# A conv/attention block, a linear-attention block and a routed expert stage on one core: expert stage joined with its combination, constants loaded earlier, router of the second stage moved one step later

## What was changed

In stage b, for all steps but the last, the transposes of ZU, their split and the router's product are taken from the end of step `it` and put into step `it + 1`, with their own buffers and signals; both halves of the second MLP product then follow each other. Six constant and weight transfers of stage c are issued in stage b, into buffers kept outside its reused memory. At the start of c the shared weights and first tokens are split, and the first gate and up products run, before the choices are ranked; the 1.5 MB transfer of the tokens HN is issued after the first tiles. The residual and the shared result are loaded in quarters by POOL's queue, one quarter per routed step, rather than in two whole transfers by SyncE. The combination moves into the same block, into memory of WG.

```diff
@@ layer1_attention, sync / vector / tensor
+                if it: store_logits(it - 1)          # ahead of the stores of U and ZU
+                load_early(sp)                       # after stage b's own weights
 def step(it):   # vector
         normalize(Y, u, my_ok)
         low_parts(it, 1, u)
+        if u == 0 and it:
+            for k in range(2):
+                low_parts(it - 1, 3, k)
 ...
+    if it:
+        router(it - 1)                              # before the K evictions
 ...
-    for u in range(2):
-        low_parts(it, 3, u)
-    lg_ps.wait(dve, it, 1)
-    ...
+    if last: (low_parts of both halves, then router(it))
 def step(it):   # tensor
-    for u in range(2):
-        transposes(it, 1, u)
-        split(it, 1, u)
-        queries(it, u)
+    transposes(it, 1, 0)
+    if it:
+        for u in range(2):
+            transposes(it - 1, 3, u)
+    split(it, 1, 0)
+    queries(it, 0)
+    transposes(it, 1, 1)
+    if it:
+        split(it - 1, 3, 0)
+    split(it, 1, 1)
+    queries(it, 1)
+    if it:
+        logits(it - 1)
     keys(it, 0)
 ...
         for p in range(MT):
             hidden(it + 1, 1, p)
-        second(it + 1, 0)
-    for u in range(2):
-        transposes(it, 3, u)
-    (router product of step it)
-    if more:
-        second(it + 1, 1)
+        for u in range(2):
+            second(it + 1, u)
+    else: (transposes(it, 3, u), logits(it))
@@ experts, sync
-                    sp.dma_start(HN[:, :, :], XSd[0:NTT * P, :]...).then_inc(hn_in, 16)
-                    (ident, tri, iota, choice, rawg, rawd of the shared expert)
                     prime(sp, signals)
                     load_tiles(0)
+                    sp.dma_start(HN[:, :, :], XSd[0:NTT * P, :]...).then_inc(hn_in, 16)
                     load_weights(0)
 ...
-                    sp.dma_start(X3[:, :, :], X3d...).then_inc(x3_in, 16)
-                    for s in range(2):
-                        y_out[s].wait_abs(sp, 16 * SHARED)
-                    sp.dma_start(SH[:, :, :], YSd...).then_inc(sh_in, 16)
                     with sp.Fori(SHARED, STEPS - 2) as it:
                         load_tiles(it + 2)
                     for s in range(2):
                         y_out[s].wait_abs(sp, 16 * STEPS)
+                    (gathers into YK and stores of the sums, as in the block that is gone)
@@ experts, gpsimd, in the loop over routed steps
-                        q = (it - SHARED - 6) // 2
+                        q, ready = it - SHARED, it - SHARED - NQ - 2
+                        if q < NQ:
+                            pool.dma_start(X3[:, part, :], ...).then_inc(x3_in, 16)
+                            (wait for all shared stores)
+                            pool.dma_start(SH[:, part, :], ...).then_inc(sh_in, 16)
+                        if 0 <= ready < NQ: (the sum of that quarter, after all eight transfers)
@@ experts, vector
+                    split_low(0, E)
+                    for s in range(2):
+                        low_tokens(0, s)
                     dve.wait_ge(lg_in, 16)
                     (top two, counts)
-                    split_low(0, E)
-                    (low_tokens(0, s))
@@ experts, tensor
+                    pe.wait_ge(padded, 1)
+                    pe.wait_ge(w_lo, 3)
+                    for s in range(2):
+                        gate_up(0, s, E)
 ...
+                    rank_choices()
                     pe.wait_ge(pos_ok, 1)
```

More of the change, by code:

```diff
@@ L1407, in layer1_attention @@
         mu_ok = sig("moments_u_ok", 2)
-        t_ps = sig("t_ps", 6)
-        x_hi = sig("x_hi", 12)
-        x_lo = sig("x_lo", 12)
+        t_ps = sig("t_ps", 4)
+        x_hi = sig("x_hi", 8)
+        x_lo = sig("x_lo", 8)
+        t3_ps = sig("t3_ps", 2)
+        x3_hi = sig("x3_hi", 4)
+        x3_lo = sig("x3_lo", 4)
         m1_ps = sig("m1_ps", MT)
@@ L1447, in turned @@
         def turned(n, u):
-            b = ((4, 5), (0, 1), (6, 7), (5, 0))[n][u]
+            b = ((4, 5), (0, 1), (6, 7), (5, 6))[n][u]
             return PS[:, b, 0:TOK], PS[0:C2, b, TOK:2 * TOK]
@@ L1501, in step @@
                         load_tokens(it + 1)
+                    if it:
+                        store_logits(it - 1)
                     u_ok.wait(sp, it, 2)
@@ L1507, in step, with store_logits @@
                         .then_inc(z_out.sem, 16)
+                def store_logits(it):
                     lg_ok.wait(sp, it, 1)
@@ L1597, in high_parts @@
                         t0_ps.wait(act, it, u + 1)
+                    elif n == 3:
+                        t3_ps.wait(act, it, u + 1)
                     else:
                         t_ps.wait(act, it, 2 * (n - 1) + u + 1)
-                    (h, _, x), done = (xin, x_hi) if n else (xin0, x0_hi)
+                    (h, _, x), done = ((xin0, x0_hi), (xin, x_hi), (xin, x_hi), (xin0, x3_hi))[n]
                     for dst, src in zip((h[:, tokens(u)], x[0:C2, tokens(u)]), turned(n, u)):
@@ L1619, in step @@
                     more = it + 1 < NIT
-                    for u in range(2):
-                        apply(it, 1, u)
-                        high_parts(it, 1, u)
+                    apply(it, 1, 0)
+                    high_parts(it, 1, 0)
+                    if it:
+                        for u in range(2):
+                            high_parts(it - 1, 3, u)
+                    apply(it, 1, 1)
+                    high_parts(it, 1, 1)
                     if more:
@@ L1632, in step @@
                         apply(it, 3, u)
-                    for u in range(2):
-                        high_parts(it, 3, u)
+                    if not more:
+                        for u in range(2):
+                            high_parts(it, 3, u)
                 apply(0, 0, 0)
@@ L1645, in low_parts @@
                 def low_parts(it, n, u):
-                    (h, l, x), high_ok, done = (xin, x_hi, x_lo) if n else (xin0, x0_hi, x0_lo)
+                    (h, l, x), high_ok, done = ((xin0, x0_hi, x0_lo), (xin, x_hi, x_lo), (xin, x_hi, x_lo), (xin0, x3_hi, x3_lo))[n]
                     high, split = turned(n, u)
-                    high_ok.wait(dve, it, 4 * max(n - 1, 0) + 2 * u + 2)
+                    high_ok.wait(dve, it, (0, 0, 4, 0)[n] + 2 * u + 2)
                     dve.tensor_tensor(l[:, tokens(u)], high, h[:, tokens(u)].bitcast(F32), ALU.subtract).then_inc(done.sem, 1)
@@ L1664, in first, with router @@
                     dve.scalar_tensor_tensor(shift0[:, :], mv0[:, :, 0], -1.0, rs0[:, :], ALU.mult, ALU.mult).then_inc(m0_ok.sem, 1)
+                def router(it):
+                    lg_ps.wait(dve, it, 1)
+                    lg_out.wait(dve, it, 0)
+                    dve.tensor_tensor(lg[:, :, :], LOGITS.rearrange("p (t e) -> p t e", e=E), bc(RBIAS, 1, NT), ALU.add)\
+                        .then_inc(lg_ok.sem, 1)
                 def step(it):
@@ L1726, in step @@
                         normalize(U, u, mu_ok)
-                    for u in range(2):
-                        low_parts(it, 3, u)
-                    lg_ps.wait(dve, it, 1)
-                    lg_out.wait(dve, it, 0)
-                    dve.tensor_tensor(lg[:, :, :], LOGITS.rearrange("p (t e) -> p t e", e=E), bc(RBIAS, 1, NT), ALU.add)\
-                        .then_inc(lg_ok.sem, 1)
+                    if last:
+                        for u in range(2):
+                            low_parts(it, 3, u)
+                        router(it)
                 for w in (W1, WQ, WK, WP, WR):
@@ L1813, in split @@
                 def split(it, n, u):
-                    if n:
+                    if n == 3:
+                        x3_lo.wait(pe, it, 2 * u + 2)
+                    elif n:
                         x_lo.wait(pe, it, 4 * (n - 1) + 2 * u + 2)
@@ L1817, in split, with by_tokens @@
                         x0_lo.wait(pe, it, 2 * u + 2)
-                def by_tokens(out, w, u, j, cols, more=False):
-                    return product(nc, out, w, xin, cols, slice((2 * u + j) * P, (2 * u + j + 1) * P), swap=True, more=more)
+                def by_tokens(out, w, u, j, cols, more=False, x=xin):
+                    return product(nc, out, w, x, cols, slice((2 * u + j) * P, (2 * u + j + 1) * P), swap=True, more=more)
                 def queries(it, u):
@@ L1842, in keys @@
                             k_rd.wait(pe, it, n - 3)
+                            if n == 3:
+                                lg_ok.wait(pe, it, 0)
                             width = 384 if c < 2 else C
@@ L1872, in second, with logits @@
                     ins.then_inc(m2_ps.sem, 1)
+                def logits(it):
+                    lg_ok.wait(pe, it, 0)
+                    for u in range(2):
+                        split(it, 3, u)
+                        for j in range(2):
+                            ins = by_tokens(LOGITS[:, (2 * u + j) * E:(2 * u + j + 1) * E], WR, u, j, slice(0, E), x=xin0)
+                    ins.then_inc(lg_ps.sem, 1)
                 def step(it):
```

(119 more changed lines are left out.)

25 lines of the change are left out of this document (7 added, 18 removed).

## What the kernel has to compute

```python
x = _L0_conv_ref(x, ...)            # windowed attention, then x + MLP(layernorm(x)) with GELU
t = _to_tokens(x)
t = t + _L1_attn_ref(_ln_t(t), ...) # linear attention: relu(q P) (relu(k P)^T v) / normalizer, projection
h = _ln_t(t)
shared_out = (silu(h @ Wg_s) * (h @ Wu_s)) @ Wd_s
logits = h @ W_router + expert_bias
top_vals, top_idx = top_k(logits, 2); rw = softmax(top_vals)
routed_out = sum_k rw[:, k] * ((silu(h @ Wg_r[e_k]) * (h @ Wu_r[e_k])) @ Wd_r[e_k])
out = t + shared_out + routed_out
```

## Where the time went without the edit

| | before |
|---|---|
| median of 3 runs | 1047.74 us |
| profiled execution, its own time | 1057.56 us |
| its span | 1055.8 us |
| PE busy | 792.2 us (75%) |
| DVE busy | 554.6 us (53%) |
| ACT busy | 395.9 us (37%) |
| POOL busy | 358.7 us (34%) |
| mean granted TensorE clock | 0.782 |

### One profiled run, no edit

One profiled execution on the slowest core, in us unless ns is written; L12 is line 12 of the kernel. 1 busy time (PEld: TensorE's weight loads), 2 busy tenths in 40 slices (PEclk: granted clock), 3 DMA queues, 4 the chain that ended last, 5 costly groups with the idle time before them and its releaser, 6 DMA issues. The chain is left out here.

```text
span 1055.8 us, 16427 instructions
## 1 busy us (share of the span) xinstructions
PE 792.2 (75%) x5202; PEld 729.3 (69%) x5203; DVE 554.6 (53%) x1441; ACT 395.9 (37%) x1005; POOL 358.7 (34%) x463
## 2 busy tenths in 40 slices
PE   4658778988787287698698789797177766999970
PEld 2547677977786247697697789696177666999960
DVE  6447569687764343625735553544364432444434
ACT  4214648686767015113114113201233432444430
POOL 7104447484657243112102102100267731233320
PEclk9656878999987558877687686785587968999995
DMA  5682551665401300001000100100455325111115
GB/s 180 217 175 93 131 137 42 163 162 140 96 2 31 111 35 16 1 1 31 16 2 16 31 2 1 31 1 30 127 180 193 120 69 153 57 55 53 56 37 179
DMA packets 58524, 83.67 MB, mean 79 GB/s; under 512 B 11720, under 2 KB 48052, under 8 KB 58464
## 3 DMA queue, kind: packets, MB, share of 16 engines
q1 hardware_dynamic: 52240, 70.95, 24.4%
q0 software_dynamic: 5504, 11.07, 3.2%
q10 hardware_dynamic: 720, 0.89, 0.3%
HBM read 48.01 MB, written 34.71 MB: 78 GB/s over the span
## 5 line engine op out<-in xcount | busy, mean ns | idle before, releaser
L1539 POOL TENSOR_TENSOR b_GLO<-b_G,b_GHI 128x256 fp32r<-128x256 f32 x48 | 34.9, 731 | 183.7 <-ACT b_GHI L1611 183.7
L475 POOL TENSOR_TENSOR a_PL<-a_PF,a_PH 98x240 fp32r<-98x240 f32 x96 | 60.1, 646 | 89.5 <-ACT a_PH L609 59.5
L179 PE MATMUL PS<-c_WG,c_XH 128*128 (+1 forms) x224 | 84.8, 379 | 4.3 <-DVE c_XS L2231 3.0
L2367 PE MATMUL PS<-c_WD,c_HH 128*128 (+1 forms) x336 | 70.4, 288 | 20.8 <-DVE c_HL L2236 20.8
L2149 POOL DMA_INDIRECT sc_routed_out<-c_Y,c_ids x40 | 38.5, 962 | 121.5 <-ACT c_Y L2194 121.2
L2243 DVE TENSOR_TENSOR c_H<-PS,c_SG 128x384 f32<-128x384 f32 x56 | 31.0, 554 | 87.4 <-PE PS L179 86.8
L2367 PEld LDWEIGHTS PS<-c_WD,c_HH 128*128 128x128 f32 x336 | 59.9, 207 | 23.3 <-DVE c_HL L2236 22.5
L179 PE MATMUL PS<-c_WG,c_XS 128*128 (+1 forms) x224 | 61.3, 357 | 0.0
L734 DVE TENSOR_TENSOR a_PL<-a_PF,a_PH 98x784 fp32r<-98x784 f32 x48 | 53.8, 1121 | 10.4 <-ACT a_PH L609 10.2
L1611 ACT ACTIVATE b_G<-PS,b_b 128x256 f32<-128x256 f32 x48 | 23.9, 497 | 89.0 <-PE PS L179 89.0
L2194 ACT ACTIVATE c_Y<-PS 128x192 f32<-128x192 f32 x56 | 18.5, 330 | 97.3 <-PE PS L2367 97.3
(11 more groups left out here) (355 smaller groups left out, 2631.9 us busy)
## 6 DMA issues: line engine op xcount, KB each, us to landing
c_rawg<-in_c_gu SPq DMA_DIRECT2D x9, 768.0 KB
a_QA<-sc_rel SPq DMA_DIRECT2D x16, 336.0 KB
c_XT<-sc_sorted SPq DMA_DIRECT2D x56, 96.0 KB, 2.2
a_QA<-sc_qk SPq DMA_DIRECT2D x16, 288.0 KB
a_KA<-sc_qk SPq DMA_DIRECT2D x16, 288.0 KB
sc_sorted<-z_zeros POOLq DMA_DIRECT2D x4, 960.0 KB, 9.7
sc_qk<-a_QKH SPq DMA_DIRECT2D x4, 768.0 KB, 4.0
sc_qk<-a_QKH SPq DMA_DIRECT2D x8, 384.0 KB, 5.6
```

The source lines that it names most:

```text
L179: ins = nc.tensor.matmul(out, a, b, start=(n == 0), stop=(n == len(terms) - 1 and not more))
L475: ins = pool.tensor_tensor(PL[0:rows, s % 2, cols], PF[0:rows, s % 2, cols], PH[0:rows, s % 2, cols].bitcast(F32), ALU.subtract)
L1539: pool.tensor_tensor(GLO[:, m, tokens(u)], G[:, k % 4, :], GHI[:, m, tokens(u)].bitcast(F32), ALU.subtract)\
L2367: ins = mm(PS[:, tile_banks(s)[0], 0:C], a[:, s, f * P:(f + 1) * P], WD[:, part, f, bass.ds(e * C, C)], start=(n == 0), stop=(n == len(ter ...
```

## Timing with the edit

The edit saved 2.8% of the run time.

The kernel after takes 1017.86 us (median; 1015.9 to 1023.14) against 1047.1 us before: a ratio of 0.972, with a 95% interval from 0.9668 to 0.9771. On a second occasion it was 1020.6 against 1050.84 us, 0.9738 (0.9699 to 0.9777). About 29 to 30 us are gone, inside the range of the prediction and 7 us more than its sum.

What follows compares the result with a forecast made beforehand. The prediction took three places to lie on the path that sets the end, work and TensorE's load otherwise unchanged: end 7, expert start 6.5, stage b 9, together 22.5 us; from 1047.7 that gives 1025 us, range 1012 to 1036.

Steps and rivals of the forecast that it cites:

- residual and shared result in quarters: Routed steps: whole transfers no longer stand ahead of the tile loads; named in the change's favour, with no figure.
- one block instead of two at the end: Last scatter to first gather: only landing and GpSimd's release stay, estimated at 3 us; about 7 us saved.
- start of the expert stage: Expert block's beginning: splits come first, ranking follows, first gated product near 766; 6.5 us saved, which shared steps should keep.
- router one step later in stage b: Three changes of step: VectorE's 7.2 us wait leaves the chain, some work returns later; 3 us net each, 9 in all.
- the risk of sharing GpSimd's queue: Four routed steps: quarters share GpSimd's queue with the scatters that release Y, which may cost a few us.
- The way to the other side: Routed steps: granted clock falls from 0.94 to 0.78, 30 us more, time 1055; slower by over 1% has chance 0.03.

## Looking back

### Why the prediction came out inside its range, and where its sum was off

The main cause of the measured outcome, 29 to 30 us less, is that waits were shortened in several places, most in the expert stage, and the largest single part is one the sum left out: 10.3 us for no longer loading residual and shared result in two whole transfers ahead of the tile loads. By the stretches of traces in which one part alone was put back:

| part | forecast | put back alone |
|---|---|---|
| residual and shared result in quarters | no figure | 10.3 us |
| one block instead of two at the end | 7 us | 7.1 us |
| start of the expert stage | 6.5 us | 6.6 us |
| router one step later in stage b | 9 us | 1.5 us (about 4 with the trace of before) |
| sum | 22.5 us | 25.5 us (28) |

The medians give 29 to 30 us, so 1 to 5 us have no part of their own. Put back alone, the parts moved the medians by only 1.6 to 5.3 us each against the second measurement of the kernel after, 15.5 us in all, with intervals of 0.4 per cent or more on either side; so the split rests on single traces and their stretches, and the times do not confirm it. That 1017.86 us lies inside the range of 1012 to 1036 is in part luck: 10.3 us were missing from the sum, and the router stood in it with 5 to 7.5 us too many.

**The term left out: the residual and shared transfers.** The prediction set the risk of sharing GpSimd's queue ("a few us") against "those whole transfers no longer stand ahead of the tile loads", with no figure for the second, and its sum had neither. The row for it was there: before the change TensorE waited 7.00 us for a tile (c_XT) behind two transfers of 1.5 MB each in SyncE's queue, and the next step took 10.4 us instead of 7.2. With the two whole transfers put back there, the wait (6.91 us) and the slow step came back and the routed steps took 162.8 us instead of 152.5. With them whole on GpSimd's queue the tiles came within 1 us of their time, but ScalarE then waited 6.18 us to write the experts' result, for the scatters behind them, and the steps took 156.4 us. In quarters neither wait appears, a tile lands in 1.9 us and a scatter in 2.8, and the feared cost of the shared queue did not appear either: the routed steps run at 7.2 us each from the second on.

What made the small transfers late is in good part that the DMA engines were full, and not only the order in a queue: while the 3.1 MB moved, at 327 to 335 GB/s, small transfers of the other queue were late too. With the large ones on GpSimd's queue, tile loads of 96 KB on SyncE's took 7.7 and 8.5 us to land; with the large ones on SyncE's queue, scatters on GpSimd's took 5.8 and 6.0 us. The Trainium skill, "DMA: Bandwidth & Descriptors", section "Issuing engines are not separate DMA queues", says that transfers issued from different engines run on the same 16 DMA engines and interleave; these landings agree with that. Its section "Queues, rings and completion order" says that each DMA engine consumes the descriptors of one queue in ring order. The tile load right behind the large transfers in SyncE's own queue took 10.3 us with them put back there, the longest of all, which agrees; but it was issued at another moment of the transfers than the others, so how much the order adds is not shown. The 6.4 us between the two placements are no measure of it: 3.3 us of slack came with them, as the tile load was issued 3.5 us ahead of its use in one and 6.8 us in the other.

**The router moved one step later: the size was far too large, and the mechanism wrong in part.** (U are the tokens after the attention, Y the next step's tokens after the MLP, Z the normalized Y.) The prediction saw that VectorE started Y 7.2 us after U because it waited for the logits, and kept 3 us of it for each of three changes of step. The 7.2 us did leave VectorE's chain (0.1 us now). But TensorE's own waiting between the first and the last U hardly fell, 34.7 us before and 32.4 and 33.9 in two traces after, because it now waits 18.9 us for Z, which it formerly covered with half of the second MLP product and the logits. With the old order put back alone, first to last U took 1.5 us longer than in the mean of six traces of the new order (238.3 against 236.8), and by the mean of both traces of the old order 4 us. What there is of a gain lies in the last of the three stretches from U to U, and it is busy time of the same matmuls, and so the clock: there the same 395 matmuls were busy 59.8 us at a granted clock of 0.81, against 63.0 us at 0.77 with the old order.

**The end: right in its mechanism, and in size by two differences that cancel.** One block saved 7.1 us where 7 were forecast. Landing and release, estimated at 3 us behind the last scatter's issue, took 1.5 us in the trace, and the gap from scatter to gather fell by 8.8 us between the traces of before and after. With the second block alone put back it grew by only 6.9 us; why the gap of before was 1.9 us longer still stays open.

**The start: right in sum.** Loading constants and shared weights earlier and ranking after the first products was to bring the first gated product 6.5 us earlier. It was forecast near 22 us after the beginning of the block and came at 20.8; of the 8.0 us gained there 1.4 were given back in the shared steps, where the forecast kept all.

**The way to the other side did not occur.** The prediction feared a fall of the clock in the routed steps to 0.78, which it called that of the stretch before; by the stage table the shared steps right before had 0.82, and 0.78 belongs to the 30 us ahead of them. In both kernels the first 8 us of the routed steps run at 0.50 to 0.66; with the tile wait gone it was 1.00 from the second step on, and before it fell once more around the wait (0.76 in the mean of the 13 us behind it). The Trainium skill, "TensorE: Matmul & The Clock Gate", section "What's actually happening", says that the engine is slowed by default and that activity releases it; the stage with the fewest gaps having the full clock agrees with that.

### What to carry to other kernels

When a change moves a large transfer out of a queue that also feeds the inner loop, look in the trace for the small load right behind it: its wait, and the slow matmuls after the wait (here 7.0 and 3.2 us), are the size of the gain, and it is to be counted even if the change is described as something else. Moving the large transfer to another queue did not free the small ones: those behind it there were late, and so were those of the first queue (7.7 and 8.5 us to landing instead of 1.9), which only an earlier issue hid from TensorE. Cutting it into quarters, one for each step, removed both waits. Taking a wait off one engine's chain is worth only what it takes off the idle time of the engine that sets the pace: count that engine's waits over the whole step, as here most of 7 us came back as a wait for the next input.

### What the runs showed of the hardware that was not expected

A change of block between the last scatter and the first gather cost 7.1 us on top of landing and release. A wait of 7 us on TensorE cost 10.3 us, as the matmuls behind it ran at the lower clock for a good part of one step (0.76 in the mean of 13 us). Two transfers of 1.5 MB at some 330 GB/s made small transfers on the other queue land in 5.8 to 8.5 us instead of 1.9 to 2.8. And stage b of the very same kernel took 237.8 us between its first and last U in one execution and 234.9 in another, with the same 1,260 matmuls busy 205.4 and 201.0 us; the four other traces with the new order fall on the same two values within 0.1 us.
